# Layer 2 of a four-layer model on eight cores: v, the third head's place scores, the quantised rows and the first reads of skewed rows in another order

### What is the reference?

```python
def _L2_attn_ref(x, w_attn, w_proj, embk, embv):      # x (4, 128 t, 128)
    q, k, v = jnp.split(x @ w_attn, 3, axis=2)         # 16 heads, d = 8
    rel = jnp.tril(idx[:, None] - idx[None, :])
    rk, rv = embk[rel], embv[rel]
    att = einsum('bhtd,bhsd->bhts', q, k) / sqrt(d) + einsum('bhtd,tsd->bhts', q, rk)
    att = softmax(where(causal, att, -inf))
    y = einsum('bhts,bhsd->bhtd', att, v) + einsum('bhts,tsd->bhtd', att, rv)
    return y @ w_proj

def _L2_ffn_ref(x, w_gate, w_up, w_down):              # hidden width 352
    h = silu(q4(x) @ q4(w_gate).T) * (q4(x) @ q4(w_up).T)
    return q4(h) @ q4(w_down).T
...
s = _L2_attn_ref(xn, ...); g = silu(_L2_ffn_ref(xn, ...)); x = x + s * g
```

### What does the change do?

Six things are moved, and no arithmetic changes.

- TensorE makes all four tiles of v right after k. Before, head 0's place scores stood between tiles 1 and 2. ScalarE copies v out ahead of head 0's place scores.
- The rows `xq` are transposed into two PSUM banks, two tiles in each, and copied to `xqT` in halves as each is done.
- `by_places(2)` and `keep_places(2)` move from before the gate and up products to after them: TensorE runs it behind the first three items' scores, ScalarE copies it behind item 0's exponent.
- Head 3's place scores move from n = 0 to n = 3 of the loop over items. Head 4's stay at n = 4.
- The first three items' scores wait for their own bank's part of the FFN (`hid_made` 1, 2, 3) and not for all four.
- SyncE issues `read_rel(0)` right behind `send_rel(0)`, then `send_rel(1)`, `read_rel(1)`, `send_rel(2)`. Before it was send 0, send 1, read 0, send 2, read 1.

```diff
--- before.py
+++ after.py
@@ -1389,6 +1389,7 @@
 
 
         gate_bank = lambda t: (pS[:, 0, :], pS[:, 1, :], pS[:, 2, :], pA[:, :])[t]
+        xqT_bank = lambda t: (pT[:, 2, :], pS[:, 1, :])[t // 2]
         up_bank = lambda t: (pT[:, 1, :], pY[:, :], pT[:, 0, :], pT[:, 2, :])[t]
 
         out_bank = lambda n: pS[:, (2, 0)[n], :]
@@ -1469,6 +1470,7 @@
 
         NORM_FROM, NORM_AT = 1, 13
 
+        PLACES_AT = [3] + [NT * h for h in range(1, HN - LEAD)]
         HIDDEN_AT, DOWN_AT = [NT * h + 1 for h in (13, 14, 15)], range(ITEMS - 1, ITEMS + 3)
 
 
@@ -1553,10 +1555,10 @@
 
                 send_terms(sp, q_dram, qp, (q_first.at(1), q_split.at(1), q_split.at(2)), 0, q_sent)
                 send_rel(0)
+                read_rel(0)
                 send_rel(1)
-                read_rel(0)
+                read_rel(1)
                 send_rel(2)
-                read_rel(1)
                 for turn in range(HN + 2):
                     if turn + LEAD < HN:
                         send_rel(turn + LEAD)
@@ -1737,18 +1739,18 @@
 
                 k_made = (k_first.at(1), k_split.at(1), k_split.at(2))
                 send_terms(act, k_dram, kp, k_made, 1, k_sent, which=(0,))
-                keep_places(0)
-                send_terms(act, k_dram, kp, k_made, 1, k_sent, which=(1, 2))
-                keep_places(1)
                 act.wait_ge(*proj_ready.at(3))
                 act.wait_ge(*vz_cleared.at(1))
                 for group_of in range(NT):
                     last = act.copy(columns(vz[:, :, :, :], group_of, NT), pT[:, 0, :].rearrange("p (t g h d) -> p t g h d", t=NT, g=NT, d=HD)[:, :, group_of, :, :])
                 last.then_inc(v_kept.sem, 1)
-                act.wait_ge(*xqT_ready.at(1))
-                act.copy(xqT[:, :], pT[:, 2, :]).then_inc(xqT_kept.sem, 1)
-                for h in range(2, LEAD):
-                    keep_places(h)
+                keep_places(0)
+                send_terms(act, k_dram, kp, k_made, 1, k_sent, which=(1, 2))
+                keep_places(1)
+                for n in range(2):
+                    mine = slice(n * S // 2, (n + 1) * S // 2)
+                    act.wait_ge(*xqT_ready.at(n + 1))
+                    act.copy(xqT[:, mine], xqT_bank(2 * n)[:, mine]).then_inc(xqT_kept.sem, 1)
                 for t in range(NT):
                     act.wait_ge(*gu_ready.at(t + 1))
                     if t >= 2:
@@ -1789,10 +1791,12 @@
                     act.activation(g_th[:, :, :], pA[:, :].rearrange("p (t d) -> p t d", t=NT), ACT.Tanh, scale=0.5).then_inc(g_tanh.sem, 1)
 
                 for n in range(ITEMS + NT * LAG + 1):
-                    if n % NT == 0 and n // NT + LEAD < HN:
-                        keep_places(n // NT + LEAD)
+                    if n in PLACES_AT:
+                        keep_places(PLACES_AT.index(n) + LEAD)
                     if n < ITEMS:
                         exps(n)
+                    if n == 0:
+                        keep_places(2)
                     if 0 <= n - 3 < ITEMS and kept_by_act(n - 3):
                         keep(n - 3)
                     if n - 1 in HIDDEN_AT:
@@ -1833,38 +1837,36 @@
                     last.then_inc(places_ready.sem, 1)
 
                 for t in range(NT):
-                    if t == 2:
-                        pe.wait_ge(*q_kept.at(1))
-                        pe.wait_ge(wide_spread, 16 * LEAD)
-                        by_places(0)
                     out = pT[:, 0, t * P:(t + 1) * P]
                     pe.matmul(out, xnT[:, t * P:(t + 1) * P], wqkv[:, 2 * D:3 * D], start=True, stop=False)
                     last = pe.matmul(out, ones[:, :], last_v[:, :], start=False, stop=True)
                 last.then_inc(proj_ready.sem, 1)
+                pe.wait_ge(*q_kept.at(1))
+                pe.wait_ge(wide_spread, 16 * LEAD)
+                by_places(0)
                 by_places(1)
 
                 pe.wait_ge(*xq_made.at(1))
                 for t in range(NT):
-                    last = pe.transpose(pT[:, 2, t * P:(t + 1) * P], xq[:, t * D:(t + 1) * D], ident[:, :])
-                last.then_inc(xqT_ready.sem, 1)
-                for h in range(2, LEAD):
-                    by_places(h)
+                    last = pe.transpose(xqT_bank(t)[:, t * P:(t + 1) * P], xq[:, t * D:(t + 1) * D], ident[:, :])
+                    if t % 2:
+                        last.then_inc(xqT_ready.sem, 1)
                 pe.wait_ge(loaded, 16 * len(weights))
                 pe.wait_ge(pool_set, 6)
 
                 for t in range(NT):
                     if t == 0:
-                        pe.wait_ge(*xqT_kept.at(1))
+                        pe.wait_ge(*xqT_kept.at(2))
                     elif t == 2:
                         pe.wait_ge(*k_kept.at(1))
                         pe.wait_ge(*v_kept.at(1))
                     elif t == NT - 1:
-                        pe.wait_ge(*places_kept.at(LEAD))
+                        pe.wait_ge(*places_kept.at(2))
                     pe.matmul(gate_bank(t)[:, 0:HID4], xqT[:, t * P:(t + 1) * P], wg[:, 0:HID4], start=True, stop=True)
                     pe.matmul(up_bank(t)[:, 0:HID4], xqT[:, t * P:(t + 1) * P], wu[:, 0:HID4], start=True, stop=True).then_inc(gu_ready.sem, 1)
 
 
-                pe.wait_ge(*hid_made.at(NT))
+                pe.wait_ge(*hid_made.at(2))
                 for t in range(NT):
                     pe.matmul(pY[:, t * P:(t + 1) * P], no_b[:, :], identb[:, :], start=True, stop=True)
 
@@ -1873,6 +1875,8 @@
                     h, t, k = n // NT, n % NT, k_of(n)
                     if n >= SB:
                         pe.wait_ge(*exp_made.at(n - SB + 1))
+                    else:
+                        pe.wait_ge(*hid_made.at(n + 1))
                     pe.matmul(pS[:, n % SB, 0:k], qs[:, h, t * P:k], ks[:, h, 0:k], start=True, stop=True).then_inc(scored.sem, 1)
 
                 def turn(n):
@@ -1943,10 +1947,14 @@
 
                 pe.wait_ge(terms_read[0], 32)
                 pe.wait_ge(*v_kept.at(1))
+                for n in range(SB):
+                    scores(n)
+                pe.wait_ge(*hid_made.at(NT))
+                by_places(2)
                 for n in range(ITEMS + 3):
-                    if n % NT == 0 and n // NT + LEAD < HN:
-                        by_places(n // NT + LEAD)
-                    if n < ITEMS:
+                    if n in PLACES_AT:
+                        by_places(PLACES_AT.index(n) + LEAD)
+                    if SB <= n < ITEMS:
                         scores(n)
                     if 0 <= n - 3 < ITEMS:
                         turn(n - 3)
```

### What did one profiled run look like?

One profiled execution on the slowest core, in us unless ns is written; L12 is line 12 of the kernel. 1 busy time (PEld: TensorE's weight loads), 2 busy tenths in 40 slices (PEclk: granted clock), 3 DMA queues, 4 the chain that ended last, 5 costly groups with the idle time before them and its releaser, 6 DMA issues. The chain is left out here.

```text
span 480.2 us, 8555 instructions; the slowest of 8 cores (472.3 to 480.2 us)
## 1 busy us (share of the span) xinstructions
PE 421.8 (88%) x2933; PEld 303.6 (63%) x2958; DVE 320.7 (67%) x806; ACT 264.1 (55%) x665; POOL 75.0 (16%) x146
## 2 busy tenths in 40 slices
PE   3899999999999978989787877878969999999984
PEld 2466756766779557988555655656735667777543
DVE  1589898999874746588693879797344567672116
ACT  3455767776666465566223867878523422115870
POOL 2114334235213102131261100000010000000000
PEclk9999999999999989899878889999987999999997
DMA  5976000000000090000068999999698560000000
GB/s 120 274 160 176 23 22 3 22 24 3 21 23 22 25 289 17 3 0 1 23 187 209 248 262 247 280 249 258 162 257 252 140 91 1 1 1 6 1 0 23
DMA packets 66905, 49.54 MB, mean 103 GB/s; under 512 B 7271, under 2 KB 62619, under 8 KB 66715
## 3 DMA queue, kind: packets, MB, share of 16 engines
q1 hardware_dynamic: 65294, 46.62, 37.0%
q0 software_dynamic: 704, 1.59, 1.3%
q10 hardware_dynamic: 864, 0.79, 0.6%
HBM read 30.81 MB, written 18.09 MB: 102 GB/s over the span
## 5 line engine op out<-in xcount | busy, mean ns | idle before, releaser
L2280 ACT ACTIVATE d_hid<-d_pX 128x512 f32<-128x512 f32 x32 | 18.9, 599 | 44.9 <-PE d_pX L2351 44.9
L1767 ACT ACTIVATE c_prob<-c_pS,c_low 128x128 f32<-128x128 f32 (+1 forms) x64 | 34.9, 545 | 15.6 <-DVE c_low L1669 15.3
L1882 PE MATMUL c_pT<-c_ident,c_prob 128*128 128x128 f32 x160 | 30.0, 287 | 7.9 <-ACT c_probT L1774 4.4
L2351 PE MATMUL d_pX<-d_xnT,wup 128*128 128x512 f32 x64 | 32.1, 614 | 0.3 <-ACT d_hid L2280 0.3
L2362 PE MATMUL d_pX<-d_wdown,d_hid 128*128 128x128 f32 x224 | 30.3, 284 | 0.0
L2362 PEld LDWEIGHTS d_pX<-d_wdown,d_hid 128*128 128x128 f32 x224 | 27.6, 196 | 1.9 <-issue 1.0
L1026 PE MATMUL a_pG<-a_projected,a_wg 128*128 128x512 f32 x48 | 25.6, 614 | 3.4 <-DVE a_act_in L532 3.4
L2299 ACT ACTIVATE d_probT<-d_pX 128x512 f32<-128x512 f32 (+1 forms) x48 | 20.9, 565 | 8.4 <-PE d_pX L2395 5.0
L757 ACT ACTIVATE a_prob<-a_pS,a_low 128x128 f32<-128x128 f32 (+3 forms) x32 | 16.9, 528 | 15.4 <-DVE a_low L544 15.4
L1033 PE MATMUL a_pU<-a_projected,a_wu 128*128 128x512 f32 x48 | 24.8, 599 | 0.1
L2201 DVE TENSOR_REDUCE d_low<-d_pY 128x1 f32<-128x256 f32 (+3 forms) x42 | 19.5, 485 | 7.6 <-PE d_pY L2339 7.5
(11 more groups left out here) (452 smaller groups left out, 1132.1 us busy)
## 6 DMA issues: line engine op xcount, KB each, us to landing
band_dram<-c_prob SPq DMA_DIRECT2D x32, 192.0 KB, 5.0
c_rel<-rel_dram SPq DMA_DIRECT2D x26, 192.0 KB, 4.8
rel_dram<-c_by_place SPq DMA_DIRECT2D x16, 256.0 KB, 5.2
c_band<-band_dram SPq DMA_DIRECT2D x16, 256.0 KB, 5.1
x_all<-x SPq DMA_DIRECT2D x8, 256.0 KB, 5.7
rel_dram<-a_beside SPq DMA_DIRECT2D x8, 256.0 KB, 3.7
ln_rows<-a_ln SPq DMA_DIRECT2D x8, 256.0 KB, 2.3
wup<-L_upT SPq DMA_DIRECT2D x8, 256.0 KB, 5.7
```

The source lines that it names most:

```text
L1767: act.activation(prob[:, h % 3, at_prob(n):at_prob(n) + k_of(n)], pS[:, n % SB, 0:k_of(n)], ACT.Exp, bias=low[:, n:n + 1], scale=-1.0, acc ...
L1882: last = pe.transpose(pT[:, bank_of["item", n], u * P:(u + 1) * P], prob[:, n // NT % 3, at_prob(n) + u * P:at_prob(n) + (u + 1) * P], ide ...
L2280: act.activation(hid[:, e % 2, c, :], up_bank(n), ACT.Gelu).then_inc(hid_made.sem, 1)
L2351: pe.matmul(up_bank(n), wup[:, e, c * P:(c + 1) * P], xnT[:, :], start=True, stop=True).then_inc(up_ready.sem, 1)
```

### How long did it take before?

| what | value |
|---|---|
| time, median of 3 runs | 481.49 us |
| the profiled execution's own time | 482.02 us |
| its span on the slowest core (core 6) | 480.2 us (all cores: 472.3 to 480.2) |
| mean granted TensorE clock, die 0 and die 1 | 0.966 and 0.961 |
| PE busy | 421.8 us, 88% of the span |
| VectorE (DVE) busy | 320.7 us, 67% |
| ScalarE (ACT) busy | 264.1 us, 55% |
| layer 2, first instruction to the load of layer 3's identity matrix | 235.65 to 355.67 us |
| layer 2's first exponent | 264.14 us |
| share of the DMA engines, 300 to 310 us, 310 to 320 us | 1.03, 1.08 |

### What was expected?

Bound: layer 2's opening chain from quantised rows to first items, then alternating ScalarE and VectorE items fed by the distance rows' round trip. 3 us gained, 3 us given back: 481.4 us, range 478.3 to 484.0.

### What happened to the run time?

The kernel now needs 0.55% more time.

The changed kernel took 484.9 us (median of 20 runs) where the kernel before took 482.5 us beside it (20 runs). The ratio of the two is 1.0055, 95% interval 1.0036 to 1.0074: slower by about 2.6 us. Runs in which one die was disturbed are left out of the ratios and means told here.

The account below looks back on a forecast made before the run.

Parts of the forecast that it names:

- The FFN would start 2.2 us sooner: Start of layer 2: transposes about 1.1 us sooner, head 2's scores (2.08 us) off the front, FFN some 2.2 us sooner.
- The first item would start about 3 us sooner: Item 0, which waited until 263.75 us for its distance rows: their earlier read lands by 260, start about 3 us sooner.
- The lead would be given back at item 4: ScalarE waits at item 4 for head 2's store (by about 266.6 us); exponent at about 267.6, against 267.43 before.
- Head 2's read would come at about 267 us: Head 2's rows, copied only behind item 0's exponent: their read is issued at about 267 us, against 264.27 before.
- Those rows would land in 3.1 to 4.1 us: Head 2's rows are there at about 271 us; item 8's exponent at 271.5 to 272, against 271.31 before.
- The rest of the layer would go as before: After item 8, where the 3 us of lead are used up, the layer goes as before.
- 3 us gained, 3 us given back: Sum over the start of layer 2: lead of 3 us at the first item, used up by item 8; 481.4 us.

### Why was the prediction wrong?

The main cause first. SyncE issues in order, and a read of skewed rows may be issued only when its store has landed. The change puts head 0's read between the stores of heads 0 and 1, and head 1's between those of heads 1 and 2. Each store then waits in the queue for the one before it to land, though it has nothing to do with it. For head 1's store this itself is 0.6 us, but the store now runs behind head 0's read and takes 8.4 us to land instead of 3.5. Head 1's read and head 2's store wait for that: the store is issued at 263.7 us instead of 255.5, and head 2's rows land at 273.7 instead of 268.4 (medians of the eight cores). VectorE reached head 2's first item (item 8; each head has four items) without a wait before, on every core; now it waits 1.7 to 4.1 us there. On the slowest cores SyncE waited 13.9 us for landings near the start of the layer instead of 2.2 us. With head 1's store put back ahead of the first read, and all else as changed, the kernel took 481.85 us, ratio to the kernel before 0.9987 (0.9955 to 1.0020), where the full change has 1.0055. With the new order alone on the kernel before it took 482.55 us, ratio 1.0027 (1.0001 to 1.0054). The Trainium skill, "DMA: Bandwidth & Descriptors", section "Anatomy of one DMA — SWDGE (gpsimd) path", says that DMA engines do not wait on semaphores, and that "any semaphore wait happens on the issuing sequencer before dispatch". The trace of SyncE's queue agrees: on the slowest core nothing was issued between 254.97 and 263.95 us.

Point by point:

- The FFN would start 2.2 us sooner. Its first product did, by 1.8 us on the slowest cores (255.16 to 253.38) and 2.5 in the median of the eight. But in the median its end came only 0.4 us sooner (261.46 to 261.10): the granted clock from 256 to 258 us was 0.65 where it was 1.00. With head 2's scores ahead of the FFN again, and all else as changed, it was 1.00 and the FFN ended at 259.75. The forecast took head 2's scores to be nothing but 2.08 us of TensorE's time, and had no term for the clock.
- The first item would start about 3 us sooner. Too much: 2.0 us on the slowest cores and 1.4 us in the median of the eight. Its rows had landed by about 260 us, as forecast (259.8, median; on the slowest core the later read was issued at 254.4 and took 5.6 us). But on the slowest core the terms of k (the copies of k that GpSimd loads for the scores) held TensorE until 261.4, and on five of the eight cores the late end of the FFN held item 0. The forecast had no term for either. That lead hardly bears on the time: head 2's first item then waited for its rows, and with only 1.4 us gained as with 3 it would have.
- The lead would be given back at item 4, because ScalarE waits there for head 2's store. The wait is real. Item 4's exponent was forecast at 267.6 us, 0.2 later than before on the slowest core; it came 0.45 later in the median (267.62) and 1.9 later on the slowest cores (269.29 against 267.43), where it also waited for head 1's rows. But it isn't what makes item 8 late. With a third buffer in place of the wait, item 4's exponent came at 266.33, item 8's at 274.44 instead of 274.22.
- Head 2's read would come at about 267 us because its scores are copied late. The instant was right (267.1, median), but by luck: the late copy alone, with head 1's store put back ahead of the first read, gives 265.95, and the new order alone gives 267.2. With the scores copied before the FFN again, the read came at 267.75 and the kernel still took 484.09 us. Head 1's read, which waits for head 1's store, stands ahead of head 2's store in the queue. The forecast followed the reads of heads 0 and 2, and left out that the queue stands still for the landings between them.
- Those rows would land in 3.1 to 4.1 us, so that item 8's exponent falls at 271.5 to 272 us. This is the term of the sum that was mis-sized. The later of head 2's two reads took 5.3 us (median), where it took 3.6 before; the rows were there at 273.7 us and not at 271, and item 8's exponent fell at 274.22, 2.84 us later than before (forecast: 0.2 to 0.7 later). On the slowest core GpSimd had issued the loads of the terms of heads 8 to 11 at 266.65 and 267.17 us, ahead of this read at 268.75; in the kernel before they came at 267.20 and 267.71, behind the read at 264.27. That these loads stretched it is argued from the order of issues and was not tested by itself.
- The rest of the layer would go as before. Right in the median of the cores: 2.84 us late at item 8, 2.84 us late at item 60, and some 2.6 us in the time.

So the sum "3 us gained, 3 us given back" was 1.4 gained at item 0 and 4.3 given back by item 8. The range, 478.3 to 484.0 us, ended below the 484.9 us measured. With the store of head 1 put back, the kernel came close to what had been forecast for the whole change: item 8's exponent at 272.18 us, and the time of before. The forecast is that of a change without the new order's waits.

Copying head 2's scores late has a small cost of its own. With the order repaired, the kernels with it and without it (which also differ in where head 2's store stands in the queue) have ratios of 0.9987 and 0.9989, which tells nothing apart; but item 8 is passed at 272.18 and 271.13, and the mean span of the eight cores is 476.3 and 475.3 us. The new order by itself has 1.0027 and the full change 1.0055, and their intervals overlap; in the mean span the order alone costs 1.5 us over the 475.5 of before. So the order is the larger part and the late copy some 1 us beside it; how the loss splits to tenths of a microsecond stays open.

### What carries over to other kernels?

Where one engine issues a chain of store, wait, read for several independent pieces, put all the stores that are ready ahead of the first read that has to wait for a landing. A read moved up to serve the first consumer is paid for by every store behind it, and before such a move the queue's waits have to be followed for all pieces. A shorter compute front is worth nothing where the first consumer is held by a transfer: with v made at once and the quantised rows copied in halves, but the old order of transfers and of head 2's scores, the FFN ended at 259.9 us instead of 261.5, and item 0's exponent did not come sooner (263.35 against 263.50 us, medians). And look for the first piece that has no slack: head 1's read was issued 5.85 us later and its rows landed at the same instant, while head 2's rows, which had been there before they were needed, became the ones that are waited for.

### What did the runs show of the hardware?

The landing time of one and the same store varied more than the difference that was studied. Head 1's store of 256 KB took 6.9 to 9.2 us to land on the eight cores of the changed kernel, in a stretch where head 0's rows and 768 KB of terms were under way, and 4.7 to 7.8 us with half of the terms (384 KB) loaded later. In the kernel before, issued ahead of head 0's read, it took 2.3 to 5.2 us. Head 1's two reads, issued when the engines had emptied (share 0.16 on the slowest core from 262 to 264 us), landed in 3.2 to 3.7 us (the later of the two, eight cores), where they took 6.9 to 9.7 us in the kernel before. The terms are issued by GpSimd and the store by SyncE, and still they slow each other. The Trainium skill, "DMA: Bandwidth & Descriptors", section "Issuing engines are not separate DMA queues", says that transfers run on the same 16 DMA engines and interleave, whichever engine starts them; the runs agree, as head 1's store took 6.2 us instead of 8.4 (medians) when GpSimd's loads of 384 KB came later.

Taking 2.08 us of TensorE's work out from ahead of the FFN left its products at the lower clock level for longer: the granted clock from 256 to 258 us was 0.65 in the median of the changed kernel's cores, and 1.00 with that work in its place.
